# Half 0's experts begin two units later in the scan of half 1

### What is the reference?

```python
mod = (silu(c) @ wmod).reshape(8, 6, 1, 128)          # sa, ca, ga, sb, cb, gb
h = layernorm(x) * (1 + ca) + sa
# attention's place: a selective scan, 128 channels x 32 states, over 512 steps
xc, z = split(h @ in_proj.T + b);  xs = silu(conv4(xc))
dt = clip(softplus(xs @ dt_w.T + dt_b), 0.001, 0.2)
state = clip(state * exp(dt * A) + dt * B_t * x_t, -10, 10);  y_t = sum_n C_t[n] * state[:, n]
x = x + ga * layernorm((y * silu(z)) @ out_w.T + out_b + h)
h = layernorm(x) * (1 + cb) + sb
# FFN: 16 experts, top 2 of them by gate, and a shared one
gates = softmax(top2(h @ Wg))
for e in range(16):
    y += (silu(h @ W1[e] + b1[e]) * (h @ W11[e] + b11[e]) @ W2[e] + b2[e]) * gates[:, e]
y += silu(h @ Ws1 + bs1) * (h @ Ws11 + bs11) @ Ws2 + bs2
x = x + gb * y
```

### What does the change do?

Expert 0 of half 0 is placed beside the seventh unit of half 1's scan, where it was beside the fifth; the fifth and sixth units now hold only their weight load. Each later expert moves by two units too, so units 26 to 39 hold experts 0 to 13, and four (14 to 17), where it was two (16 and 17), are placed behind the four items of half 1's middle, one behind each. The units place "q" of expert x+2 and "h1" of expert x+4 beside expert x; so all the "h1" of half 0 are still inside the scan, and "q" of experts 16 and 17 (with their gates) now stands in the list of the rest. The five warm products stand behind the last of the rest, so behind the second item of the middle before, and behind the fourth after.

```diff
         if v < len(first):
             items += unit(u, weights + first[v][0], None, first[v][1], [("norm2", 0)] * (v == 2))
+        elif v < len(first) + 2:
+            items += unit(u, weights)
         else:
             beside = list(weights)
             if v >= 8 and v % 3 == 0 and split < DEDICATED:
@@ -175,7 +177,8 @@
             items += unit(u, beside, x)
             x += 1
     items += [("res", 1), ("prod", NU - 1), ("ysum_last", NU - 1), ("gate_y", 1)]
-    rest = [[("hid", y)] + [("h11", y + 1)] * (y + 1 < NE) + [("second", y)] for y in range(x, NE)]
+    rest = [[("hid", y)] + [("h11", y + 1)] * (y + 1 < NE) + [("second", y)] + q(y + 2) * (y + 2 < NE)
+            + h1(y + 4) * (y + 4 < NE) for y in range(x, NE)]
```

### What did one profiled run look like?

How to read it: one execution, slowest core, us unless ns; L and a number is a source line. 1 busy time by engine, 2 the same in 40 slices (tenths; PEclk the granted TensorE clock), 3 DMA queues, 4 the chain that set the end, 5 groups by cost and what they waited for, 6 DMA issues and landing times.

```text
span 256.8 us, 3723 instructions; the slowest of 8 cores (251.4 to 256.8 us)
## 1 busy us (share of the span) xinstructions
PE 187.8 (73%) x1056; PEld 161.4 (63%) x1056; DVE 197.2 (77%) x371; ACT 156.6 (61%) x444; POOL 141.1 (55%) x145
## 2 busy tenths in 40 slices
PE   0883006117090899886989898999999689999993
PEld 0562005015070698664878787888998589999993
DVE  2567748999799995986789999999995883445562
ACT  2459698979587857435386796769344853333330
POOL 5102366749893933432097679796972104466551
PEclk9999555756657755965899999999999979999999
DMA  6209994799987904930251341420000002222100
GB/s 154 78 10 191 231 276 134 149 283 318 351 250 189 332 0 127 276 148 4 62 153 54 145 143 41 145 43 20 20 4 0 0 3 63 66 59 59 53 16 22
DMA packets 13685, 30.02 MB, mean 117 GB/s; under 512 B 3632, under 2 KB 8416, under 8 KB 13664
## 3 DMA queue, kind: packets, MB, share of 16 engines
q1 hardware_dynamic: 12624, 28.78, 39.0%
q10 hardware_dynamic: 1040, 1.01, 1.6%
HBM read 29.35 MB, written 0.43 MB: 116 GB/s over the span
## 4 chain that ended last, share of the span: by engine, by line
PE 30%; issue 22%; DVE 18%; POOL 17%; DMA 7%; ACT 3%; POOLq 1%; ACTq 1%; DVEq 0%; SPq 0%
PE f L588 9%; PE y_sum L562 8%; POOL S L507 8%; DVE e L978 6%; DMA Ct<-bc_rows 4%; POOL Bt L455 4%; PE f L585 4%; POOL Ct L466 3%; PE y_sum L605 3%; DMA wmod_sb<-in_wmod 2%; DVE HID L1068 2%; ACT e L758 2%; DVE f L978 2%; DVE W1L L995 1%; DVE DD L972 1%
## 5 line engine op out<-in xcount | busy, mean ns | idle before, releaser
L562 PE MATMUL y_sum<-Ct,y_order 128*128 128x256 f32 (+1 forms) x200 | 51.2, 417 | 45.7 <-DVE Ct L988 45.7
L758 ACT ACTIVATE e<-CC,absA 128x128 f32<-128x128 f32 x217 | 65.6, 354 | 20.7 <-DVE Ct L988 17.6
L562 PEld LDWEIGHTS y_sum<-Ct,y_order 128*128 128x128 f32 x200 | 40.2, 248 | 53.2 <-DVE Ct L988 28.8
L978 DVE TENSOR_TENSOR_SCAN e<-DD,e 128x774 f32<-128x774 f32 (+1 forms) x34 | 63.6, 1871 | 0.3
L466 POOL TENSOR_TENSOR Ct<-Ct,IV 128x384 f32<-128x384 f32 (+1 forms) x40 | 42.1, 1054 | 35.5 <-ACT IV L774 29.6
L507 POOL TENSOR_TENSOR S<-S,GR 128x512 f32<-128x512 f32 x32 | 42.7, 1335 | 33.8 <-ACT S L832 26.5
L455 POOL TENSOR_TENSOR Bt<-Bt,U 128x384 f32<-128x384 f32 (+1 forms) x39 | 41.1, 1056 | 17.1 <-DMA Bt<-bc_rows 17.1
L588 PE MATMUL f<-h2T,WE 128*128 128x256 f32 x144 | 40.7, 408 | 0.0
L832 ACT ACTIVATE S<-f,WE 128x256 f32<-128x256 f32 x36 | 15.1, 470 | 23.9 <-PE f L582 23.9
L588 PEld LDWEIGHTS f<-h2T,WE 128*128 128x128 f32 x144 | 26.9, 208 | 2.5
L774 ACT ACTIVATE IV<-CC,negA 128x256 f32<-128x256 f32 x58 | 26.5, 497 | 0.7 <-ACT gT L810 0.7
(11 more groups left out here) (189 smaller groups left out, 317.8 us busy)
## 6 DMA issues: line engine op xcount, KB each, us to landing
WE<-in_wexp SPq DMA_DIRECT2D x18, 386.0 KB, 9.9
Bt<-bc_rows SPq DMA_DIRECT2D x6, 768.0 KB, 7.4
Ct<-bc_rows SPq DMA_DIRECT2D x6, 768.0 KB, 6.6
Bt<-bc_rows SPq DMA_DIRECT2D x4, 896.0 KB, 12.4
Ct<-bc_rows SPq DMA_DIRECT2D x4, 896.0 KB, 14.7
GR<-gate_rows SPq DMA_DIRECT2D x26, 128.0 KB, 2.9
GR<-gate_rows ACTq DMA_DIRECT2D x4, 128.0 KB, 3.2
cs<-in_consts SPq DMA_DIRECT2D x1, 336.0 KB, 4.5
```

The source lines that it names most:

```text
L562: last = mm(YSA[:, cols], y_order[:, :], Ct[step % CRING][:, j * TB + cols.start:j * TB + cols.stop], start=first and j == 0, stop=False, ...
L758: last = A(eb(i)[:, j * SEG + 1:(j + 1) * SEG].rearrange("p (t w) -> p t w", w=2), c, ACT.Exp, scale=absA[:, n0 + j:n0 + j + 1])
L978: own(V.tensor_tensor_scan(e, DD[i % 2][:, 0:n * SEG], e, 0.0, ALU.subtract, ALU.min))
```

### How long did it take before?

| what | value |
|---|---|
| median of 3 runs | 258.22 us |
| the profiled execution's own time | 258.64 us |
| its span on the slowest core (core 2) | 256.8 us |
| VectorE busy | 197.2 us (77%) |
| TensorE busy | 187.8 us (73%) |
| ScalarE busy | 156.6 us (61%) |
| GpSimd busy | 141.1 us (55%) |
| mean granted TensorE clock, core 2 | 0.841 |

### What happened to the run time?

Change in run time: +4.2%.

The change took 270.82 us (median of 4 runs, 268.26 to 271.99), the kernel before 258.26 us: the ratio is 1.0419, interval 1.0364 to 1.0474, so it is 4.2% slower. (That ratio stands for 10.8 us; the two medians lie 12.6 us apart.) The profiled execution of the change took 268.26 us, its slowest cores 266.5 us of span; it is the quickest of the four, so the traces show about 9.7 us (266.5 against 256.8) of a loss of 11 to 13 us.

What follows compares the result with a forecast made beforehand. Half 1's scan was taken as paced by VectorE, the middle as one chain of VectorE, GpSimd and TensorE. Terms -0.6 + 4.5 - 1.7 + 0.4 = +2.6 gave 260.8 us, range 258.3 to 263.0.

Steps and rivals of the forecast that it cites:

- -0.6 us in the scan: Scan of half 1: of four VectorE instructions removed, only the q behind the wait for exponentials is a gain, 0.6 us.
- +4.5 us on half 1's first h1: Middle: the moved work makes TensorE start half 1's first layers 4.5 us later.
- -1.7 us given back by the clock: Half 1's first layers: the clock, low before (0.72), should stay full with extra work ahead, giving back about 1.7 us.
- +0.4 us for a cold start: Scan: experts beginning on a cooler TensorE may cost up to 1 us; entered in the sum as +0.4.
- 1.9 for the transposes: Middle: two q on VectorE, and h11 of 17 and second product of 16 on TensorE, delay X2n's transposes about 1.9 us.
- 3.3 for what follows the router product: Middle, TensorE: second product of 17 and five warm products (2.32) directly follow the router product, some 3.3 us before first layers.
- VectorE's wait for ScalarE's exponentials at the sixth unit: Scan: the 1.60 us wait stays, as the exponentials do not move, so three of four removed instructions ahead gain nothing.
- The two q on VectorE: Middle: two q come in front of the statistics on VectorE, +1.2 us.
- The warm products: Middle, TensorE: five products (2.32 us), in a gap before, now directly follow the router product, ahead of half 1's first layers.

### Why was the prediction wrong?

The direction was right, the size was not: 260.8 us was forecast, with 263.0 as the upper bound, and 270.82 us came, 4.2% above the kernel before (ratio 1.0419).

**Main cause.** What was moved did not leave the path. It went to the places where TensorE, which takes its items in order, has half 1's work waiting behind it: the last two units of the scan, and the middle. From the scan's last prod (VectorE's last product of the scan) to TensorE's transposes of half 1's gates the path took 17.5 us in the median core before and 25.4 us after. In order that is 3.2 and 5.3 us to yg, the first instruction of the middle; 7.6 and 12.2 on to the transposes of X2n, the normed x of half 1; 2.3 and 4.8 to half 1's first h1; and 4.4 and 3.1 to the gate transposes. Everything behind is unchanged at 44.0 us. These 7.9 us and 0.9 us in the scan make 8.8 us.

By cause: 2.1 us are the backlog at the scan's end. 4.3 us are the longer queue and VectorE list of the middle even at full clock, since one core of the change kept its clock full and took 18.6 us from yg to the gate transposes, against 14.3. About 1.5 us are the low clock in the middle (20.1 us in the median core; up to 2.9 on the slowest). 0.9 us are the scan. One run takes it apart the other way: with the early start restored but four experts still in the middle, the path from the last prod was 20.8 us and the kernel 1.2% slower than before (ratio 1.0115), so the middle's load costs by itself. The other, larger part hangs on the late start, in the backlog, the scan and the clock.

The forecast was -0.6 us in the scan, +4.5 us on half 1's first h1, -1.7 us given back by the clock and +0.4 us for a cold start, +2.6 us in all. Measured on the median core are +0.9 in the scan, +2.1 at its end, which had no term, +7.1 from yg to the first h1 (17.0 against 9.9), and -1.3 in the block behind it. The +4.5 was also short of its own parts, 1.9 for the transposes and 3.3 for what follows the router product; the 0.7 us between are not accounted for.

**The step that failed first: nothing was counted at the scan's end.** The prediction let the scan end 0.6 us earlier and the middle begin right there. But each unit issues h1 of the expert four ahead. With experts 14 and 15 beside the last two units, as before, no h1 was left to issue; with 12 and 13 there, h1 of experts 16 and 17 came in front of the last sums of y, 1.1 us each. VectorE's wait ahead of yg, for the sum of y, grew from 2.6 to 4.8 us, and the span from the last prod to yg from 3.2 to 5.3 us on all eight cores. With a delay of one unit instead of two the span was 4.2 us. With the weight products of those two h1 left out it was 3.6 us on all eight cores and the kernel took 265.71 us (ratio 1.0270), though a part of that gain is a full clock in the middle of that execution.

**The gain in the scan, -0.6 us, was a loss of 0.9 us.** That VectorE's wait for ScalarE's exponentials at the sixth unit would swallow what was removed ahead of it was right: the wait grew from 1.60 to 5.88 us on the slowest core, and the seed behind it came 10.6 us behind half 0's first q, where it had come 10.8 us behind it in the slowest core before (8.8 to 10.9 us over the cores, before and after). The price of a cold TensorE, put at 0.4 us, was too small: on that core TensorE had been idle for 7.0 us when the first expert began at 132.55, its granted clock was 0.50 there, ScalarE's tanh waited 3.9 us for h1, and VectorE waited 1.37 us for exponentials behind that tanh. That this is the clock's doing is seen in the run with a delay of one unit: on the core where the clock was back at 1.00 six us behind that seed, the wait did not occur and the scan took 63.5 us, as before the change; where it was still 0.50 the wait was 1.65 us and the scan took 65.5.

**The transposes of X2n, put at +1.9 us, came 4.6 us later behind yg** (12.2 against 7.6 us). The two q on VectorE were right at 0.6 us each. Missed on VectorE: the two instructions that write X (the residual sum) took 1.63 us instead of 0.61, as one of them took 1.37 us while GpSimd ran the second gate product that had moved into the middle. With a delay of one unit that gate product is not there, and they took 0.60 us. X2n so came 9.4 us behind yg where it came 6.9. The h11 of expert 17 and the second product of 16 in TensorE's queue, which the prediction named, held the transposes 1.0 us more at full clock (11.0 us with the clock full); the low clock made it 12.2. When h11's weight products and three of the four second products of 16 were left out, the transposes came at 10.0 us.

**The clock was expected to stay full, with 1.7 us given back; it fell first.** Between the moved items TensorE waits for VectorE, 1.22 and 2.15 us at a time, and was busy 0.85 of 3 us; then, on seven of the eight cores, the granted clock fell, on core 6 from 1.00 to 0.68 and 0.50, the lower of the two levels (1.2 GHz), and a second product took 2.05 us instead of 1.05. With that gap filled by the five warm products the clock stayed at 1.00 through the middle on all eight cores. But the gap alone does not decide it: behind the same waits the clock stayed full on one core of the change, on three with the early start restored, and on seven with the weight products of the two h1 left out; and in the kernel before it fell from 1.00 to 0.72 (over 3 us) on the slowest core with no idle time of TensorE over 0.72 us behind yg. What else decides is not shown. The 1.3 us that the first-layer block gave back (3.1 against 4.4) came true, but only behind all this. The Trainium skill, "TensorE: Matmul & The Clock Gate", section "What's actually happening", says that the throttled clock is the default and activity releases it; the trace agrees where the clock moved, as it fell behind the stretch in which TensorE was busy for 0.85 of 3 us and rose again under back-to-back products. The cost shows most in the run that left about 2 us of products out of the middle (at full clock): the transposes of X2n came 2.2 us earlier and the first layers no earlier, since the warm products took 3.94 us at the low clock (ratio 1.0392, hardly below the change's 1.0419).

**The warm products were priced rightly and matter as forecast.** Behind the last expert they lie ahead of half 1's first layers; leaving them out brought those 2.1 us nearer to the transposes of X2n, and the kernel took 266.0 us (ratio 1.0274). Putting them back behind the second item of the middle, where TensorE has its gap, kept the clock at 1.00 there, brought the same span from 4.8 to 2.5 us and the one from yg to the transposes from 12.2 to 11.0, and gave 265.77 us (ratio 1.0269).

**What stays open.** The profiled execution of the change is its quickest of four (268.26 us). The 8.8 us in its median core and 9.7 in its slowest are traced; 1 to 3 us more in the median of the runs are not. Its cores differ first in when they reach the seed of the sixth unit (123.8 to 128.3 us; before the change 124.0 to 129.2), then in where the clock changed level (89.0 to 91.7 us from there to the gate transposes, against 80.2 to 81.0 before). In its two slowest cores a late seed and the longest path came together. Whether that makes up the rest in the slower executions was not tried.

### What carries over to other kernels?

Before work is moved out of a stage, see what runs ahead of it: a software pipeline that issues h1 (the first part of an expert's first layer) four items ahead moves those too, and at the stage's end they stand in front of the one product that the next stage waits for. On an engine that takes its queue in order, a gap can be filled with what belongs to nobody only while the gap lies ahead of the critical item; filler tied to "when the rest is done" moves onto the path once the rest grows. Count a removed item as gained only if no wait for another engine lies between it and the stage's end.

### What did the runs show of the hardware?

Less work did not bring TensorE to the next half sooner: with about 2 us of products left out of the middle, the ten matmul records of the five filler products took 3.94 us at granted clocks of 0.50 and 0.76, against 2.32 us at 1.00, and the first layers came at the same time. The five filler products did no harm once placed in a gap: yg to the transposes of X2n took 11.0 us and from there to the first layers 2.5, against 12.2 and 2.7 without them, and the kernel's times are the same (265.77 and 266.0 us). A stretch in which TensorE was busy for 0.85 of 3 us was followed, over the next 3 us, by a granted clock of 0.61 to 0.71 on seven cores and of 1.00 on the eighth, in the same execution of the same program.

VectorE and GpSimd held each other up: X, with both of its large inputs (om and XG) read from SBUF, took 1.37 us for one of its two instructions beside GpSimd's gate product and 0.34 to 0.35 us without one (in the kernel before, and with a delay of one unit, where that gate product is gone from the middle), and the gate product took 1.67 us there and 1.27 in the scan. The Trainium skill, "SBUF — State Buffer", section "SBUF: two separate sides", describes an exclusive lock on a port pair that the two engines share, held for a whole instruction; the two durations agree with that.
